# x in two parts by token, the set-up steps planned with the first pair, and the feed-forward weights treated in the third pair

## The diff under test

x is loaded in two halves by token with a semaphore each, the first ahead of `w_d` and of pair 0's q and k weights, the second behind them. The turning of x (XT), the latent product (LAT), pair 0's projections and their copies are steps of the plan, tied half by half: groups 0 to 3 need the first half alone. The feed-forward weights are loaded by the sync queue into the `ffn` tensor; their quantisation (qw, ew, finw), transposes (WT) and copies (wcopy) are steps that begin after pair 1's last addition. Pair 0 runs its groups in the order 0, 1, 4, 2, 5, 3, 6, 7, and pair 7 starts with 1, 0 where it had 0, 1. The planner also charges ScalarE 1300 ns for each change between exponentials and silu.

```diff
-ORDERS_OF_PAIRS = [[4, 0, 5, 1, 6, 2, 7, 3]] * LAST + [[0, 1, 4, 2, 5, 3, 6, 7]]
+
+ORDERS_OF_PAIRS = [[0, 1, 4, 2, 5, 3, 6, 7]] + [[4, 0, 5, 1, 6, 2, 7, 3]] * (PAIRS - 2) + [[1, 0, 4, 2, 5, 3, 6, 7]]
...
-LATE = {"PE": 230, "ACT": 120, "DVE": 120, "POOL": 60}
-CHANGE = 140
-HOLD = 100
+LATE = {"PE": 230, "ACT": 120, "DVE": 120, "POOL": 60, "SP": 0}
+
+
+CHANGE = {"PE": 140, "ACT": 1300}
+HOLD = {"PE": 100, "ACT": 0}
...
-            steps[("silu", x, t)] = Step(a, 460, [("up", x, t)], 0)
+            steps[("silu", x, t)] = Step(a, 460, [("up", x, t)], 0, mode="silu")
...
 
+def first_steps(steps):
+
+    either, v, pe = ("ACT", "DVE"), ("DVE",), ("PE",)
+    steps[("x", 0)] = Step(("SP",), 4500)
+    steps[("x", 1)] = Step(("SP",), 2000, [("x", 0)])
+    for s in range(2):
+        steps[("XT", s)] = Step(pe, 900, [("x", s)], 0, both("xcopy", s), "full")
+        steps[("LAT", s)] = Step(pe, 1716, list(both("xcopy", s)), 0, both("lcopy", s), "column")
+        for h in range(2):
+            steps[("xcopy", s, h)] = Step(either, 560, [("XT", s)], 0)
+            steps[("lcopy", s, h)] = Step(either, 560, [("LAT", s)], 0)
+    last = ("add", 1, ORDERS_OF_PAIRS[1][-1])
+    for q, lengths in enumerate(([950, 190, 450, 960, 560, 970, 970], [510, 180, 290, 530, 340, 540, 540])):
+        for st in range(QSTEPS):
+            if st == 5:
+                steps[("ew", q)] = Step(("ACT",), (850, 430)[q], [last], 4)
+                last = ("ew", q)
+            steps[("qw", q, st)] = Step(v, lengths[st], [last] + ([("finw", 0)] if (q, st) == (1, 1) else []), 4)
+            last = ("qw", q, st)
+        steps[("finw", q)] = Step(("POOL",), (1500, 790)[q], [last], 0)
+        steps[("WT", q)] = Step(pe, (830, 490)[q], [("finw", q)], 4,
+                                ((("wcopy", 0), ("wcopy", 1)), (("wcopy", 2),))[q], "full")
+    for k in range(3):
+        steps[("wcopy", k)] = Step(("ACT",), (410, 410, 720)[k], [("WT", k // 2)], 3)
+
+
+def halves_used(g):
+
+    return (0,) if g < NG // 2 else (0, 1)
+
+
 def attention_steps(steps):
     either = ("ACT", "DVE")
-    last_s = last_scale = last_t = last_m = last_o = None
+    last_s = last_scale = last_t = last_m = last_o = last_p = None
 
     def follow(last):
         return [last] if last else []
     for p in range(PAIRS):
-        if p > 0:
-            for w, s in PROJECTIONS:
-                steps[("P", p, w, s)] = Step(("PE",), 1716, [last_s], 2, both("pcopy", p, w, s), "column")
-                for h in range(2):
-                    steps[("pcopy", p, w, s, h)] = Step(either, 560, [("P", p, w, s)], 2)
-                last_s = ("P", p, w, s)
+        for w, s in PROJECTIONS:
+            after = [last_s] if p > 0 else list(both("xcopy" if w == "q" else "lcopy", s))
+            steps[("P", p, w, s)] = Step(("PE",), 1716, after + follow(last_p), 2, both("pcopy", p, w, s), "column")
+            for h in range(2):
+                steps[("pcopy", p, w, s, h)] = Step(either, 560, [("P", p, w, s)], 2)
+            last_p = ("P", p, w, s)
         for s in range(2):
-            steps[("V", p, s)] = Step(("PE",), 1716, follow(last_m) + ([("V", p, 0)] if s else []), 1,
-                                      both("vcopy", p, s), "column")
+            after = follow(last_m) if p > 0 else list(both("lcopy", s))
+            steps[("V", p, s)] = Step(("PE",), 1716, after + ([("V", p, 0)] if s else []), 1, both("vcopy", p, s),
+                                      "column")
...
-                    if p > 0:
-                        after += [c_ for w, s in PROJECTIONS for c_ in both("pcopy", p, w, s)]
+                    after += [c_ for s in halves_used(g) for w in "qk" for c_ in both("pcopy", p, w, s)]
...
-                        steps[("exp",) + it + (h,)] = Step(("ACT",), 243 + 0.83 * m, [("max",) + it + (h,)], 0)
+                        steps[("exp",) + it + (h,)] = Step(("ACT",), 243 + 0.83 * m, [("max",) + it + (h,)], 0, mode="exp")
...
-                steps[("X", p, g)] = Step(("ACT",), 130, [("F", p, g)], 0)
+                steps[("X", p, g)] = Step(("ACT",), 130, [("F", p, g)], 0, mode="exp")
...
                 if k == 0:
-                    after += [c_ for s in range(2) for c_ in both("vcopy", p, s)]
+                    after += [c_ for s in halves_used(g) for c_ in both("vcopy", p, s)]
...
-    ring, last_ring, mode = [], None, None
+    ring, last_ring, modes = [], None, {"PE": None, "ACT": "exp"}
...
-                if e == "PE" and st.mode != mode:
-                    start += CHANGE
-                key = (start + (HOLD if e == "PE" and st.mode != mode else 0), rank, start)
+                changes = st.mode and st.mode != modes[e]
+                if changes:
+                    start += CHANGE[e]
+                key = (start + (HOLD[e] if changes else 0), rank, start)
                 if best is None or key < best[0]:
                     best = (key, it, e)
         (_, _, start), it, e = best
...
-        if e == "PE":
-            mode = st.mode
+        if st.mode:
+            modes[e] = st.mode
...
+first_steps(STEPS)
 attention_steps(STEPS)
 feed_forward_steps(STEPS)
 ORDERS, ENDS = lay_out(STEPS)
 USE, FILL, TAKEN, NTH = {}, {}, {}, {}
 for _it in ORDERS["PE"]:
     for _n in range(len(STEPS[_it].freed_by)):
-        USE[(_it, _n)] = FIRST_USES + len(USE)
+        USE[(_it, _n)] = len(USE)
     if STEPS[_it].freed_by:
-        FILL[_it] = FIRST_FILLS + len(FILL) + 1
-    TAKEN[_it] = FIRST_USES + len(USE)
+        FILL[_it] = len(FILL) + 1
+    TAKEN[_it] = len(USE)
+
+FIRST_S, FIRST_M = {}, {}
+for _it in ORDERS["PE"]:
+    for _s in halves_used(_it[2]) if _it[0] in ("S", "M") else ():
+        (FIRST_S if _it[0] == "S" else FIRST_M).setdefault((_it[1], _s), _it)
...
-        scratch = probs_of[5][:, :, :, :].rearrange("p a b c -> p (a b c)")
-        wgu_n = scratch[:, 0:6 * C].rearrange("p (n c) -> p n c", c=C)
-        wd_n = scratch[:, 768:768 + FF]
-        w_units, w_magic = scratch[:, 1536:1536 + 768], scratch[:, 2304:2304 + 768]
-        w_amax, w_qscale = scratch[:, 3072:3072 + 48], scratch[:, 3200:3200 + 48]
+        ffn = sb("ffn", [P, 4480])
+        wgu_n = ffn[:, 0:6 * C].rearrange("p (n c) -> p n c", c=C)
+        wd_n = ffn[:, 768:768 + FF]
+        w_units, w_magic = ffn[:, 1120:1120 + 768], ffn[:, 1888:1888 + 768]
+        w_amax, w_qscale = ffn[:, 2656:2656 + 48], ffn[:, 2704:2704 + 48]
 
         def part(a, n):
             return x_lat[:, a:a + n]
...
+                if USE[(it, n)] >= RING:
+                    pe.wait_ge(bank_free[bank_of(it, n)], USE[(it, n)] // RING)
...
+            elif it[0] in ("xcopy", "lcopy"):
+                _, part, h = it
+                use, to = (("XT", part), xT) if it[0] == "xcopy" else (("LAT", part), latT)
+                a = part * 1024 + h * BANK
+                wait_filled(e, use)
+                ins = copy(to[:, a:a + BANK], banks[bank_of(use, h)][:, :])
...
-            for k in range(2):
-                sp.dma_start(resid[:, k * 8:(k + 1) * 8, :], x_t[:, k * 8:(k + 1) * 8, :]).then_inc(x_loaded, 16)
-            sp.dma_start(w_d[:, :], w_kv_down).then_inc(wd_loaded, 16)
-
             def load_qk(p):
...
+            sp.dma_start(resid[:, 0:8, :], x_t[:, 0:8, :]).then_inc(x_loaded[0], 16)
+            sp.dma_start(w_d[:, :], w_kv_down).then_inc(wd_loaded, 16)
             load_qk(0)
+            sp.dma_start(resid[:, 8:16, :], x_t[:, 8:16, :]).then_inc(x_loaded[1], 16)
             load_v(0)
-            load_o(0)
             sp.wait_ge(tables_cast, 1)
             sp.dma_start(tables_b[HEAD:P, :], tables_b[0:HEAD, :]).then_inc(tables_moved, 16)
-
-            sp.wait_ge(ring_filled, 8)
+            sp.dma_start(wgu_n[:, 0:2, :], w_gate[0:256, :].rearrange("(n p) c -> p n c", p=P)).then_inc(ffw_loaded, 16)
+            sp.dma_start(wgu_n[0:96, 2, :], w_gate[256:FF, :]).then_inc(ffw_loaded, 16)
+            sp.dma_start(wgu_n[:, 3:5, :], w_up[0:256, :].rearrange("(n p) c -> p n c", p=P)).then_inc(ffw_loaded, 16)
+            sp.dma_start(wgu_n[0:96, 5, :], w_up[256:FF, :]).then_inc(ffw_loaded, 16)
+            sp.dma_start(wd_n, w_down).then_inc(ffw_loaded, 16)
+            load_o(0)
+
+            wait_filled(sp, ("P", 0) + PROJECTIONS[-1])
             load_qk(1)
             for p in range(1, PAIRS):
                 wait_filled(sp, ("V", p - 1, 1))
...
+                    elif it == ("finw", 0):
+                        finish(2, 0, wgu_n.rearrange("p n c -> p (n c)"), w_units, w_qscale, 6 * C)
+                    elif it == ("finw", 1):
+                        finish(2, 1, wd_n, w_units[:, 0:FF], w_qscale[:, 0:FF // BLK], FF)
                     elif it[0] == "fin0":
...
-            finish(2, 0, wgu_n.rearrange("p n c -> p (n c)"), w_units, w_qscale, 6 * C)
-            finish(2, 1, wd_n, w_units[:, 0:FF], w_qscale[:, 0:FF // BLK], FF)
             body()
 
...
+            def project_copy(it):
+                _, p, w, part, h = it
```

(167 more changed lines are left out.)

## The program it belongs to

```python
x = LN(x + attention(x));  x = LN(x + ffn(x))          # x: 1 x 2048 x 128, f32
def attention(x):                                       # 16 heads of 64, causal
    latent = x @ w_kv_down                              # 2048 x 128
    k, v = split(latent @ w_kv_up);  q = x @ w_q        # 2048 x 1024 each
    att = softmax(where(causal, q @ k.T * 64 ** -0.5, -inf))
    return (att @ v) @ w_out
def ffn(x):                                             # every operand in FP4 blocks of 16
    h = silu(fp4(x) @ fp4(w_gate).T) * (fp4(x) @ fp4(w_up).T)   # 2048 x 352
    return fp4(h) @ fp4(w_down).T
def fp4(a):                                             # per block of 16 along the last axis
    scale = max(max(abs(block)) / 6, 1e-12)
    return nearest_of(0, .5, 1, 1.5, 2, 3, 4, 6)(abs(a) / scale) * sign(a) * scale
```

## The kernel as it stood

| what | value |
|---|---|
| median of 3 runs | 974.43 us (974.11 to 976.95) |
| the profiled execution's own time, and its span | 976.93 us, 975.1 us |
| PE (TensorE matmuls) busy | 875.3 us, 90% |
| PE weight loads | 551.9 us, 57% |
| DVE (VectorE) | 715.3 us, 73% |
| ACT (ScalarE) | 664.8 us, 68% |
| POOL (GpSimd) | 428.8 us, 44% |

### Profiler output for the unedited kernel

The page is one execution under the profiler, slowest core; times in us unless marked ns, Lnnn a source line. Parts: engine busy times, 40 slices in busy tenths (PEclk is TensorE's granted clock), DMA queues, the critical chain, the costliest instruction groups (busy, mean ns, idle before and its releaser), DMA issues.

```text
span 975.1 us, 25144 instructions
## 1 busy us (share of the span) xinstructions
PE 875.3 (90%) x9993; PEld 551.9 (57%) x9993; DVE 715.3 (73%) x1589; ACT 664.8 (68%) x1858; POOL 428.8 (44%) x704
## 2 busy tenths in 40 slices
PE   6679999999999999999999999999999988889663
PEld 2446556655655566555665566556664745557443
DVE  1577777787787777886688777876777599878774
ACT  4477766776677766875688667776777588786432
POOL 0064263456345544435343634563454309727131
PEclk9789999999999999999999999999999999999865
DMA  3000000000000000000000000000000000000000
GB/s 86 4 2 1 2 7 7 1 2 7 1 8 1 5 3 7 2 2 7 8 2 2 7 7 3 1 7 3 7 2 2 3 4 2 1 7 7 6 17 11
DMA packets 10115, 6.46 MB, mean 7 GB/s; under 512 B 784, under 2 KB 10000, under 8 KB 10000
## 3 DMA queue, kind: packets, MB, share of 16 engines
q1 hardware_dynamic: 9088, 4.31, 1.6%
q10 hardware_dynamic: 912, 0.54, 0.2%
HBM read 3.75 MB, written 1.05 MB: 5 GB/s over the span
## 4 chain that ended last, share of the span: by engine, by line
PE 76%; DVE 10%; POOL 5%; ACT 4%; issue 3%; DMA 1%; SPq 0%; ACTq 0%; POOLq 0%; DVEq 0%
PE y_ps L933 23%; PE bank L889 22%; PE bank L914 14%; PE bank L866 6%; POOL probs L565 4%; DVE negmax L716 4%; PE bank L876 3%; PE bank L947 3%; ACT probs L616 2%; DVE turned L709 2%; PE bank L1015 1%; PE bank L997 1%; POOL x_lat L578 1%; DVE ffn L778 1%; DMA resid<-in_L_attn_x_dram 1%
## 5 line engine op out<-in xcount | busy, mean ns | idle before, releaser
L565 POOL TENSOR_SCALAR probs<-probs,scales 128x512 f32<-128x512 f32 (+3 forms) x640 | 392.6, 636 | 436.3 <-DVE scales L745 417.1
L616 ACT ACTIVATE probs<-bank,negmax 128x512 f32<-128x512 f32 (+3 forms) x640 | 392.8, 630 | 32.6 <-DVE negmax L716 27.3
L716 DVE TENSOR_REDUCE negmax<-bank 128x1 f32<-128x512 f32 (+3 forms) x640 | 353.1, 602 | 60.0 <-PE bank L897 38.2
L889 PE MATMUL bank<-kT,qT 64*128 64x512 f32 (+3 forms) x1280 | 308.6, 564 | 13.3 <-ACT probs L616 7.8
L933 PE MATMUL y_ps<-turned,v 128*64 128x256 f32 (+1 forms) x2304 | 256.2, 371 | 1.9 <-DVE turned L709 1.3
L709 DVE COPY turned<-bank 128x512 f32<-128x512 f32 (+1 forms) x288 | 185.0, 655 | 70.8 <-PE bank L914 69.7
L914 PEld LDWEIGHTS bank<-ident,probs 64*128 64x128 f32 x4352 | 168.8, 142 | 112.4 <-issue 99.8
L602 ACT COPY turned<-bank 128x512 f32<-128x512 f32 (+1 forms) x288 | 157.6, 564 | 100.3 <-PE bank L914 98.1
L914 PE MATMUL bank<-ident,probs 64*128 64x64 f32 x4352 | 191.9, 230 | 32.1 <-issue 20.4
L933 PEld LDWEIGHTS y_ps<-turned,v 128*64 128x64 f32 x2304 | 158.9, 137 | 100.9 <-issue 31.2
L616 ACT ACTIVATION_READ_ACCUMULATOR probs<-bank,negmax 128x1 f32 x640 | 134.5, 210 | 0.0
(11 more groups left out here) (96 smaller groups left out, 534.7 us busy)
## 6 DMA issues: line engine op xcount, KB each, us to landing
resid<-in_L_attn_x_dram SPq DMA_DIRECT2D x2, 512.0 KB, 5.2
out_dram<-ffn SPq DMA_DIRECT2D x8, 128.0 KB, 1.8
w_qp<-in_L_attn_w_q_dram SPq DMA_DIRECT2D x8, 64.0 KB, 2.0
w_kp<-in_L_attn_w_kv_up_dram SPq DMA_DIRECT2D x8, 64.0 KB, 2.1
w_vp<-in_L_attn_w_kv_up_dram SPq DMA_DIRECT2D x8, 64.0 KB, 2.0
w_op<-in_L_attn_w_out_dram SPq DMA_DIRECT2D x8, 64.0 KB, 1.9
probs<-in_L_ffn_w_down_dram ACTq DMA_DIRECT2D x1, 176.0 KB, 5.7
probs<-in_L_ffn_w_gate_dram ACTq DMA_DIRECT2D x1, 128.0 KB, 3.9
```

The source lines that it names most:

```text
L565: pool.tensor_scalar(row, row, scales[:, g, t, h, c:c + 1], 1.0, ALU.mult, ALU.mult).then_inc(rows_scaled, 1)
L616: act.activation(probs_of[g][:, t, h, a:a + m], banks[bank_of(use, h)][:, 0:m], ACT.Exp, bias=negmax[:, g, t, h, c:c + 1], scale=1.0, accu ...
L716: dve.tensor_reduce(negmax[:, g, t, h, c:c + 1], banks[bank_of(use, h)][:, 0:m], AX.X, ALU.max, negate=True).then_inc(max_ready, 1)
L889: ins = pe.matmul(into[h][:, 0:m], qT[rows, i * P:(i + 1) * P], kT[rows, a:a + m], start=True, stop=not end)
```

## Measured

Run time went down by 2.5%.

The kernel after takes 950.77 us (median of 4 runs, 947.98 to 955.46) against 975.04 us (974.11 to 976.95): 24.3 us less, ratio 0.9753 with a 95% interval of 0.9709 to 0.9798. That is faster, as forecast, but twice the forecast gain and outside the range of 955 to 969. The profiled execution of after took 947.98 us and is its fastest, and the one of before (976.93 us) is its slowest, so the two traces lie 28.9 us apart in span. Stage by stage that is what has to be found, but 4.6 us of it are the choice of executions. The four executions of after spread with the granted clock: their spans are 946.2, 947.7, 950.2 and 953.7 us at mean clocks of 0.980, 0.979, 0.975 and 0.972.

A forecast was written before the change was run, and what follows sets the result against it. TensorE was taken to bound the kernel, 95% busy in the middle, leaving only the ends to win. Terms 2 + 8 + 1.5 + 2.5 + 1 - 1.5 = 13.5 us, taken as 12.5, gave 962 us, between 955 and 969.

The forecast's parts named there:

- The bound: Whole kernel: TensorE bounds it, 95% busy from 360 us to 840 us, so only the two ends can be won.
- x in two halves: Start: the first transpose, waiting until 7.34 us for all of x, begins at about 5 us, a gain of 2.
- The wait for the weights: After the projections, near 22.5 to 32.22 us: taking the feed-forward weights' chain out of the path removes about 8 us of waiting.
- The slow clock: After that wait: clock falls to 0.65, values projection takes 5.55 us where 3.9 is needed, about 1.5 us more.
- The ramp: Start of pair 0: small groups first start transposes and value products early and overlap set-up, worth perhaps 2.5 us.
- The price of the moved work: Third pair: moved VectorE, ScalarE and GpSimd work should mostly fit, costing 1 to 1.5 us of TensorE stalls.
- The other orders: End: orders of pairs 0 and 7 and ScalarE's 1.3 us table-change price can shift it, 0 to 2 us gained.
- The forecast way to the other side: Every pair: blocked instructions ahead of ready ones lose 2 us each, 16 us in all, ending at 978 us; slower 0.04.

## Afterwards

### Why the prediction was right in direction, and wrong in size and about the end

The kernel became 24.3 us faster, and 12.5 were forecast. The main cause is at the start, as forecast: TensorE no longer waits there for the feed-forward weights, and pair 0 begins with its small groups. With the weights alone moved out of the prologue, pair 0 ended 13.0 us earlier (151.4 in place of 164.4 us) and the kernel took 968.8 us. All of the change but the order of pair 0 brought its end to 150.7 us, and with the small groups first it came at 141.3 us (pair 1 then took 1.5 us more). Net of everything up to the end of pair 2 that is 17.6 us of the 28.9 between the two traces. A second gain of 10.7 us, which the prediction had counted as 1, lies in the stretch behind pair 6, which holds the last pair's attention and the feed-forward. Exchanging groups 0 and 1 in pair 7 of the kernel before, and nothing else, gave 965.0 against 975.7 us.

The step that failed is the one on the end: it was priced by ScalarE's table loads, at 0 to 2 us, and what moved there was the whole placement of the last pair. Between the two traces it makes 9.7 us of the miss (10.7 against 1). The rest is in the terms up to the end of pair 2, which sum to 12.5 us with the moved work's price taken off, and measured 17.6 in the traces, and about 16 between all traces with the old start and all with the new (371.5 against 355.4 us at the end of pair 2).

- *The bound.* TensorE bounds the middle and only the two ends can be won: right. Pairs 3 to 5 took 104.0 us each in both kernels.
- *x in two halves, 2 us.* Too high. TensorE's wait for x fell from 7.3 to 5.0 us, and a second wait of 1.5 us for the other half gave most of it back. With pair 0's old order, the split and the planned prologue together were worth 0.7 us against the weights moved alone (150.7 and 151.4 us at the end of pair 0). The split lets groups 0 to 3 start on half of x; whether small groups first would gain as much without it was not run.
- *The wait for the weights, 8 us of idling.* Right in kind, a little high: moving them alone took 6.3 us of idling from the start. Of the 8.3 us of waiting that went, 2.0 came back as idling elsewhere before pair 0 ended.
- *The slow clock, 1.5 us.* This term was mis-sized. The 3.9 us that it took for the values elsewhere is a mean with pair 0's own 5.55 us in it; the other seven pairs took 3.7 us ((31.3 - 5.55) / 7), and in the kernel after pair 0 took 3.49, 2.1 less than before. And it was counted for the values projection alone. But the granted clock was 0.65 from 30 to 40 us and low again up to 76 us (0.74 from 56 to 66 us), each time after TensorE had idled: the lower level, 1.2 GHz, for parts of the stretch. At equal work, TensorE's busy time up to the end of pair 2 was 6.2 us longer than in the kernel after, whose clock stayed full there, and 4.1 us longer between the means of the traces with either start. With the weights alone moved it fell by 5.5 us, so most of this seems to have come with their wait; it is one trace. The Trainium skill, "TensorE: Matmul & The Clock Gate", section "What's actually happening", says that throttled is the default state and that activity releases it. The trace agrees: the values projection took 5.55 us where it came behind 8.3 us of waiting with only 1.4 us of transposes between, and 3.49 us behind continuous work.
- *The ramp, 2.5 us.* Mis-sized too, and the largest miss at the start: the small groups first are worth 7.9 us net. Over pairs 0 and 1, at equal work, TensorE idles 22.6 us without them and 16.8 with them, and is busy 232.1 us in place of 230.0. The 2.1 us of busy time are part of the clock's 6.2, not beside it.
- *The price of the moved work, 1 to 1.5 us.* Too low. The third pair took 107.9 us in place of 104.0, both with all of the change and with the weights alone: 1.3 us are TensorE's own work and 2.7 us stalls. The 1.3 us are the weights' transposes, which had taken 2.3 us at the start, so it is the 2.7 us that the forecast had too low. The 1.5 us of ScalarE work leave out the copies of the transposes, another 1.5 us in the trace of before. The mean loads of 77% and 73% on VectorE and ScalarE did not show the crowding: the quantisation fell into the first 30 us of the pair, where VectorE was then busy 26.4 us and TensorE 26.2, against 22.9 and 28.5 us in the first 30 us of the next pair.
- *The other orders, 0 to 2 us at the end.* This is the step that failed. The stretch behind pair 6 fell from 195.1 to 184.4 us. The prediction looked to the table loads, and those are part of it, but no more: with Exp for the silu, and so no table load at all, the kernel before gained 4.1 us there. With the row factors of pair 7 put ahead of the waiting maxima, it gained 5.1 us. And the kernel after with the old order, with or without the planner's price for a load, kept 184.7 to 185.3 us, although one of them has seven loads as before. What the runs show in its place is that the plan of before had a bad placement there: group 4's row factors, by which GpSimd scales its probabilities, came late, GpSimd idled (0.91 us busy of the first 20), and TensorE stalled behind its late scalings and behind ScalarE's exponentials (4.4 and 2.6 us), with the granted clock at 0.91, 0.98 and 0.85 in the three windows from 800 to 860 us. In the kernel after the waits for scalings are 0.7 us, and the clock is 1.00 up to the end of attention. The change moved the plan into a better placement, and that was luck: by the plan's own durations the stretch is 172.0 us in place of 172.4, so nothing in the planner aimed at it.

The Trainium skill, "ScalarE activation tables: per-element evaluation and per-set limits", section "What a function is on this engine", puts two functions of different sets one table load of 1283 ns apart. The trace agrees to the nanosecond (1283), and seven of these are 9.0 us of ScalarE time, of which 4.1 us showed in the result.

What stays open: whether the late factors (5.1 us) and the table loads (4.1 us) add up to the whole 10.7 us. They were not taken out together, and with the factors first everything behind them was placed anew. Both sizes are also near the spread of the stretch itself: with one and the same plan it took 184.4 and 187.7 us, by 3.7 us more of TensorE busy time at a lower mean clock (0.88 against 0.90). What set the clock lower there was not found.

The forecast way to the other side, a plan that loses 2 us to blocked instructions in every pair and so ends at 978 us, did not occur: pairs 3 to 5 together took 312.0 and 312.1 us.

### What to carry to other kernels

When a wait is taken from the engine that bounds, count what that engine runs slower afterwards and not only the wait: here the busy time of equal work was up to a third of the gain by the end of the third pair (6.2 of 17.6 us between the two traces, 4.1 of 16.1 between the means of all traces with either start). Try beginning a pipelined phase with its smallest items, so that every stage behind gets work early: here it gave 7.9 us. And where a greedy planner places the work, look at the engine that is least busy right behind a phase boundary, and at each edit's effect far from where it was made: a change of two group numbers moved 10 us here, and not for the reason that it was made for.

### What the runs showed that was not expected

- Exchanging two small groups in one of eight pairs is worth 9.8 us of 195, and undoing it in the kernel after costs next to nothing (184.7 us against 184.4).
- The same instructions at the start took 164.4 us in the trace of before and 162.1 us with only the gate's function changed, which first runs at 831.6 us: the mean granted clock was 0.94 and 0.95, and TensorE's busy time 137.57 and 134.63 us. Two more traces with this start have 162.9 and 164.5 us. So this start also pays a clock cost that differs by some 2 us from one execution to the next.
- Placing the quantisation of the weights (14 VectorE instructions, 8.8 us) in a pair in which that engine has a quarter of its time free still cost 2.7 us of TensorE stalls.
